# One edge column in sixteen looked up in a transposed SBUF table by ScalarE and VectorE

**Profile.** One profiled execution on the slowest core, in us unless ns is written; L12 is line 12 of the kernel. 1 busy time (PEld: TensorE's weight loads), 2 busy tenths in 40 slices (PEclk: granted clock), 3 DMA queues, 4 the chain that ended last, 5 costly groups with the idle time before them and its releaser, 6 DMA issues.

```text
span 12695.0 us, 138414 instructions
## 1 busy us (share of the span) xinstructions
PE 7046.1 (56%) x26735; PEld 5555.0 (44%) x26735; DVE 5481.1 (43%) x13723; ACT 1285.4 (10%) x4110; POOL 9494.8 (75%) x9989
## 2 busy tenths in 40 slices
PE   5455455455455533333333333347777777777777
PEld 4444444444444533333333333335555555555555
DVE  6555555555555333333333333343333333333332
ACT  1000000000000000000000000011111111111111
POOL 5777777777777677777777777767777777777777
PEclk6555555555555555555555555555555555555555
DMA  3333333333333333333333333333333333333333
GB/s 114 92 92 92 92 92 92 92 92 92 92 92 92 107 92 92 92 92 92 92 92 92 92 92 92 92 106 86 86 87 86 87 87 86 86 87 86 87 87 93
DMA packets 980877, 1162.54 MB, mean 92 GB/s; under 512 B 504974, under 2 KB 752752, under 8 KB 980602
## 3 DMA queue, kind: packets, MB, share of 16 engines
q0 software_dynamic: 319200, 490.93, 19.0%
q1 hardware_dynamic: 661546, 671.36, 15.7%
q10 hardware_dynamic: 112, 0.04, 0.0%
HBM read 651.86 MB, written 509.46 MB: 91 GB/s over the span
## 4 chain that ended last, share of the span: by engine, by line
POOL 37%; issue 32%; DMA 15%; DVE 14%; POOLq 1%; PE 0%; DVEq 0%; ACT 0%; ACTq 0%; SPq 0%
POOL rows_ring L453 36%; DMA rows_ring<-table,src_ring 15%; DVE state_ring L979 10%; DVE rows_ring L964 4%; POOL agg L488 2%; POOLq L263 0%; PE bank L543 0%; DVEq L963 0%; PE bank L518 0%; DVE act_t L858 0%; DMA agg<-running,row_ring 0%; DMA resid<-in_x 0%; POOLq L451 0%; DMA fix_vals<-running,fix_row 0%; DMA running<-fix_vals,fix_row 0%
## 5 line engine op out<-in xcount | busy, mean ns | idle before, releaser
L453 POOL DMA_INDIRECT rows_ring<-table,src_ring x9675 | 9176.8, 949 | 3046.9 <-issue 2733.9
L598 PE MATMUL bank<-w_edge_sb,attr_ring 32*128 32x96 f32 x12900 | 3149.2, 426 | 2465.1 <-DMA attr_ring<-in_ea 2464.0
L964 DVE TENSOR_TENSOR rows_ring<-bank,rows_ring 128x480 f32<-128x480 f32 x1935 | 1272.3, 658 | 6407.8 <-DMA rows_ring<-table,src_ring 6407.8
L598 PEld LDWEIGHTS bank<-w_edge_sb,attr_ring 32*128 32x128 f32 x12900 | 2841.6, 324 | 2707.8 <-issue 2617.0
L979 DVE SCALAR_TENSOR_TENSOR state_ring<-state_ring,keep_ring,rows_ring 128x96 f32<-128x96 f32 x9675 | 3110.7, 322 | 445.2 <-DVE rows_ring L964 126.5
L616 PE MATMUL bank<-attr_ring,w_h_sb 18*96 18x512 f32 x1290 | 1297.2, 1106 | 931.5 <-DMA attr_ring<-in_ea 929.3
L606 PE MATMUL bank<-lo_hot,hi_hot 128*98 128x128 bf16 x3225 | 496.1, 318 | 2017.8 <-DVE hi_hot L958 2017.8
L629 PE MATMUL bank<-w_e_sb,hid_ring 97*128 97x96 f32 x6450 | 1579.1, 432 | 0.0
L629 PEld LDWEIGHTS bank<-w_e_sb,hid_ring 97*128 97x128 f32 x6450 | 1423.7, 329 | 178.8 <-issue 178.8
L606 PEld LDWEIGHTS bank<-lo_hot,hi_hot 128*98 128x98 bf16 x3225 | 360.2, 194 | 2173.4 <-DVE hi_hot L958 2173.4
L761 ACT ACTIVATE keep_ring<-keep_mul,far_below 128x5 f32 (+1 forms) x1290 | 385.5, 299 | 7627.8 <-DVE state_ring L979 7627.0
(11 more groups left out here) (101 smaller groups left out, 1070.5 us busy)
## 6 DMA issues: line engine op xcount, KB each, us to landing
running<-state_ring SPq DMA_DIRECT2D x1935, 240.0 KB, 2.0
rows_ring<-table,src_ring POOLq DMA_INDIRECT x9675, 2.5
attr_ring<-in_ea SPq DMA_DIRECT2D x1290, 80.0 KB, 2.2
src_ring<-in_src SPq DMA_DIRECT2D x1935, 2.5 KB, 1.7
attr_ring<-in_ea SPq DMA_DIRECT2D x645, 45.0 KB
feat_dram<-feat_t SPq DMA_DIRECT2D x42, 336.0 KB, 3.5
prev_t<-feat_dram SPq DMA_DIRECT2D x42, 336.0 KB, 3.7
table<-store SPq DMA_DIRECT2D x28, 336.0 KB, 2.3
```

The lines of the kernel that those rows point to most:

```text
L453: pool.indirect_dma_start(rows_ring[:, r, c, :], None, table[k][:, :], bass.IndirectOffsetOnAxis(ap=src_ring[:, r, c:c + 1], axis=0),).the ...
L598: last = nc.tensor.matmul(term[r][:, c * D:c * D + D], attr_ring[0:DE0, r, c * P:c * P + P], w[:, :], start=True, stop=True)
L964: v.tensor_tensor(flat(rows_ring[:, r]), term[r][:, 0:BD], flat(rows_ring[:, r]), join).then_inc(combined[k], 1)
```

**Timings so far.**

| | before |
|---|---|
| time, median of 3 runs | 12,721.39 us (12,693.76 to 12,722.85) |
| profiled execution: time / span | 12,696.8 us / 12,695.0 us |
| POOL busy | 9,494.8 us (75%), 9,176.8 us of it in 9675 gathers of 949 ns |
| PE busy / DVE busy / ACT busy | 7,046.1 us (56%) / 5,481.1 us (43%) / 1,285.4 us (10%) |
| chain of waits, by engine | POOL 37%, issue 32%, DMA 15%, DVE 14% |
| one-hots of the first layer, five columns | 816 ns and 657 ns on VectorE |
| granted TensorE clock | 0.503 |

**Computes.**

```python
# layers 1 and 2 (x is h, then c1)
msg = x[src] @ W_msg + edge_attr_32 @ W_edge
agg = segment_max(msg, dst);  agg = where(isneginf(agg), 0, agg)
x   = leaky_relu(agg + x @ W_root + b)
# layer 3
w   = relu(edge_attr_17 @ W1.T + b1) @ W2.T + b2
agg = segment_sum(w * x[src], dst)
x   = relu(x @ Ws.T + bs + agg @ Wn.T + bn)
# around them: layernorm + relu before, residual adds after
```

**Patch.** Rounds have 16 columns (four batches of four) instead of 15 (three of five), which gives 202 rounds a layer, unrolled in pairs. The last column of each round isn't gathered: the node stage also leaves the table transposed in SBUF (`table_t`, 96 partitions by 12,544 nodes), the 128 source indices of that column are loaded into one partition, read into registers, and 128 single columns of `table_t` are copied into `look_t`, 96 by ScalarE and 32 by VectorE, a quarter of them in each batch of the round before. TensorE transposes the result, and ScalarE places it in `rows_ring`. To make room in SBUF the residual moves to DRAM, two large integer and float tiles go, and node rows are kept on chip instead of in DRAM.

```diff
-SB = 5
-RING = 3
+SB = 4
+RING = 4
+COLS = SB * RING
+LOOK = COLS - 1
+ACT_ROWS = 96
+ACT_PART = ACT_ROWS // RING
+DVE_PART = (P - ACT_ROWS) // RING
...
+        def gathers(r):
+            return SB - 1 if r == RING - 1 else SB
...
+            def load_idx(k, i, h):
+                sp.dma_start(look_idx[0:1, h, :], src[:, bass.ds(i * COLS + LOOK, 1)].rearrange("p o -> o p"),
+                             allow_slow_non_contiguous=True
+                             ).then_inc(idx_loaded[h], 16)
...
             def edge_phase(k):                                   # SyncE
+                def body(j, first, left):
+                    for h in range(2):
+                        i = j * 2 + h
+                        for r in range(RING):
...
+                            if r == (3 if first and h == 0 else 0) and h + 3 < 2 * left:
+                                sp.wait_ge(looked, k * ITERS + i + 2)
+                                sp.wait_ge(looked_v, k * ITERS + i + 2)
+                                load_idx(k, i + 3, 1 - h)
+                            if h + 1 < 2 * left:
+                                sp.wait_ge(gathered[k][r], (i + 1) * 16 * gathers(r))
+                                load_src(k, (i + 1) * RING + r, r)
+                                sp.wait_ge(hid_mm if k == 2 else term_ready[k], i * RING + r + 1)
+                                load_attr(k, (i + 1) * RING + r, r)
+                            sp.wait_ge(scanned[k], i * RING + r + 1)
+                            sp.dma_start(running_v[:, bass.ds((i * RING + r) * BD, BD)], flat(state_ring[:, r])
+                                         ).then_inc(dumped[r], 16)
...
+                def look_up(i, h, r, nth):                        # ScalarE
...
+                    _, nodes = nc.values_load_multi_w_load_instructions(
+                        look_idx[0:1, h, r * ACT_PART:(r + 1) * ACT_PART], engines=[mybir.EngineType.Activation],
+                        min_val=0, max_val=NPAD - 1, skip_runtime_bounds_check_because="every source is a node")
+                    for e, node in enumerate(nodes, r * ACT_PART):
+                        last = nc.scalar.copy(look_t[:, h, e:e + 1], table_t[:, bass.ds(node, 1)])
+                    if r == RING - 1:
+                        last.then_inc(looked, 1)
+                def place(i):
+                    act.wait_ge(look_turned, k * ITERS + i + 1)
+                    if not (isinstance(i, int) and i == 0):
+                        act.wait_ge(scanned[k], i * RING)
+                    nc.scalar.copy(rows_ring[:, RING - 1, SB - 1, :], look_ps[:, 0:D]).then_inc(look_placed, 1)
+                def body(j, first, left):
+                    for h in range(2):
+                        i = j * 2 + h
+                        keep(i, h, first)
+                        for r in range(RING):
+                            if k == 2:
+                                hidden(i, r, first and h == 0)
+                            if h + 1 < 2 * left:
+                                look_up(i + 1, 1 - h, r, j + h)
+                        place(i)
...
+                        for r in range(RING):                     # VectorE, round i
+                            b = i * RING + r
+                            if k == 0:
+                                one_hots(b, h, r, first and h == 0)
+                            if h + 1 < 2 * left:
+                                look_up(i + 1, 1 - h, r, j + h)   # as above: 8 rows, v.tensor_copy, then looked_v
+                            dve.wait_ge(term_ready[k], b + 1)
+                            dve.wait_ge(gathered[k][r], (i + 1) * 16 * gathers(r))
+                            if r == RING - 1:
+                                dve.wait_ge(look_placed, k * ITERS + i + 1)
+                            v.tensor_tensor(flat(rows_ring[:, r]), term[r][:, 0:BD], flat(rows_ring[:, r]), join
+                                            ).then_inc(combined[k], 1)
...
```

More of the change, by code:

```diff
@@ L224, in gnn_program @@
         PHASES = range(4)
-        rowidx_loaded = [[sem(f"node_rows_loaded_{k}_{q}") for q in range(NRING)] if k else None for k in PHASES]
+        x_loaded = {k: [sem(f"inputs_loaded_{k}_{q}") for q in range(NRING)] for k in (0, 2, 3)}
         agg_loaded = [[sem(f"aggregates_loaded_{k}_{q}") for q in range(NRING)] if k else None for k in PHASES]
@@ L237, in gnn_program @@
         feat_ready = {k: sem(f"features_ready_{k}") for k in (0, 1, 2)}
-        resid_kept = {2: sem("residual_kept_2")}
+        resid_stored = [sem(f"residual_stored_{q}") for q in range(NRING)]
         transposed = [sem(f"features_transposed_{k}") for k in PHASES]
@@ L258, in tile_cols, with pair_loop, in_layer @@
             return banks[k // HALF][:, (k % HALF) * D:(k % HALF) * D + D]
[L260 to L264, removed]
+        def pair_loop(eng, body):
+            body(0, True, PAIRS)
+            with eng.Fori(1, PAIRS - 2) as j:
+                body(j, False, PAIRS)
+            body(PAIRS - 2, False, 2)
+            body(PAIRS - 1, False, 1)
+        def in_layer(k, transfers):
+            return (transfers + k * ITERS) * 16
+        def gathers(r):
+            return SB - 1 if r == RING - 1 else SB
         def node_loop(eng, body):
@@ L300, in node_cols, with node_tiles, load_x @@
             return bass.ds((i * NRING + q) * (NB * D), NB * D)
+        def node_tiles(i, q):
+            return bass.ds((i * NRING + q) * NB, NB)
         @block.sync
         def _(sp):
+            def load_x(k, i, q, first):
+                if k == 0 and not first:
+                    sp.wait_ge(normed[0], (i - 1) * NRING + q + 1)
+                if k == 2 and not first:
+                    sp.wait_ge(node_act[2], (i - 1) * NRING + q + 1)
+                if k == 3 and not first:
+                    sp.wait_ge(store_ready[3], (i - 1) * NRING + q + 1)
+                if k == 3:
+                    sp.dma_start(flat(x_ring[:, q]), resid_dram[:, node_cols(i, q)]).then_inc(x_loaded[3][q], 16)
+                else:
+                    sp.dma_start(x_ring[:, q], x_v[:, node_tiles(i, q), :]).then_inc(x_loaded[k][q], 16)
             def node_phase(k):
                 def loads(i, q, first):
[L310 to L314, removed]
+                    if k == 0:
+                        load_x(k, i, q, first)
+                        return
                     if not first:
@@ L319, in loads @@
                                  ).then_inc(prev_loaded[k][q], 16)
+                    if k > 1:
+                        load_x(k, i, q, first)
                 def stores(i, q, first):
@@ L330, in stores @@
                     sp.wait_ge(feat_ready[2] if k == 2 else store_ready[k], i * NRING + q + 1)
-                    dest = out[:, node_cols(i, q)] if k == 3 else table_v[k][:, node_cols(i, q)]
+                    dest = (out_v if k == 3 else table_v[k])[:, node_tiles(i, q), :]
                     source = feat if k == 2 else store
-                    sp.dma_start(dest, flat(source[:, q])).then_inc(stored[k][q], 16)
+                    sp.dma_start(dest, source[:, q]).then_inc(stored[k][q], 16)
                 if k == 0:
-                    cut = NRING * NB * D
-                    sp.dma_start(resid[:, 0:cut], x[:, 0:cut]).then_inc(s_x_first, 16)
-                    sp.dma_start(resid[:, cut:NT * D], x[:, cut:NT * D]).then_inc(s_x_rest, 16)
+                    for q in range(NRING):
+                        loads(0, q, True)
                     sp.dma_start(dst_sb[:, :], bass.AP(tensor=dst.tensor, offset=0, ap=[[T, P], [1, T + 1]])
@@ L349, in node_phase, with after @@
                     sp.dma_start(running[P * T:P * T + 1, :], zeros[0:1, 0:D]).then_inc(s_zrow, 16)
-                    node_loop(sp, lambda i, first: [stores(i, q, first) for q in range(NRING)])
+                    def after(i, first, more):
+                        for q in range(NRING):
+                            if more:
+                                loads(i + 1, q, False)
+                            stores(i, q, first)
+                    after(0, True, True)
+                    with sp.Fori(1, NITERS - 1) as i:
+                        after(i, False, True)
+                    after(NITERS - 1, False, False)
                     return
[L352 to L356, removed]
                 for q in range(NRING):
                     sp.wait_ge(feat_stored[k - 1][q], 16 * NITERS)
+                if k == 3:
+                    for q in range(NRING):
+                        sp.wait_ge(resid_stored[q], 16 * NITERS)
                 if k > 1:
@@ L384, in edge_phase @@
             def edge_phase(k):
[L385 to L401, removed]
+                def body(j, first, left):
+                    for h in range(2):
+                        i = j * 2 + h
+                        for r in range(RING):
+                            if first and h == 0 and r == 2:
+                                sp.wait_ge(looked, k * ITERS + 1)
```

(208 more changed lines are left out.)

233 lines of the change are left out of this document (106 added, 127 removed).

**Effect.** The edit cost 17.1% of the run time.

| | before | after |
|---|---|---|
| time, median | 12,719.85 us (12,693.76 to 12,722.85) | 14,886.18 us (14,881.08 to 14,899.86) |
| ratio | | 1.171, 95% interval 1.169 to 1.173 |
| profiled span | 12,695.0 us | 14,879.4 us |
| gathers, GpSimd busy in them | 9675, 9,176.8 us | 9090, 8,621.5 us |
| VectorE / ScalarE busy | 5,481.1 / 1,285.4 us | 7,629.7 / 6,625.0 us |

A forecast was written before the change was run, and what follows sets the result against it. GpSimd was taken to bound the kernel in its edge loops, held up by SyncE's order: rounds of 21.6, 22.8 and about 23 us in the three layers gave 202 × 67.4 + 700 = 14,300 us, range 13,400 to 16,000.

The forecast's parts named there:

- 606 × 18.6 + 700 = 11,970 us if nothing stood in the way: Whole kernel: 606 rounds of 15 gathers at 18.6 us, plus about 700 us outside the edge loops.
- The chain from the last gather of the third batch to the first gather of the next round: Edge loops: steps from that gather's start until GpSimd can start the next round, put at 8.0 us.
- Gather to join: In that chain: the join starts 2.56 us after the third batch's last gather starts.
- Join and scan: In that chain: VectorE's join and four steps on the third batch, about 2.0 us.
- VectorE's eight lookups: In that chain: eight small copies with their register loads, put at 1.1 us.
- Indices to gather: In that chain: after SyncE issues the transfer, the source indices land after 1.7 us.
- work for 3.7 us: Edge loops: the work GpSimd has during the 8.0 us chain.
- its 21.6 us: Edge loops: one round without one-hots or hidden layer, the 8.0 us chain plus eleven more gathers.
- 22.8 us in the first layer with its one-hots: First layer's edge loop: one round takes 22.8 us, against 21.6 us without the one-hots.
- About 23 us: Third layer's edge loop: one round, with ScalarE's 96 lookups alternating with the hidden layer.
- ScalarE's lookups at some 0.16 us: Edge loops: time of each of ScalarE's 96 lookups a round, from a small copy recorded at 196 ns, overlapped.
- The risk that ScalarE alone sets the round: Upward risk in the third layer: at 0.25 us a lookup ScalarE's round alone is over 24 us.
- The strongest way to the other side: Edge loops: VectorE reaches its last lookups early enough, GpSimd is not starved, 11,970 us; faster by over 0.3% had 0.10.

**Why the prediction was right, and where its sum was short.**

The prediction was 14,300 us with slower as by far the likeliest side; measured were 14,886 us.

The main cause, as forecast: SyncE works in program order, and the change put a wait for the lookups of round i+1 at the head of its round i, ahead of the source indices that GpSimd needs to go on. VectorE ends those lookups only in the fourth batch of the same round. So GpSimd idled about 5 us a round (3,035 us in 606 rounds), and a round took 23.4 to 23.6 us where it had taken 18.8. With that wait and the transfer behind it moved to the fourth batch, and no other edit, the kernel took 12,057 us, a round 18.76 us, and GpSimd's idle time for source indices fell from 3,035 to 29 us. With the waits in place and the lookups replaced by one copy per engine and round it still took 14,244 us. So the order cost some 2,830 us (14,886 less 12,057; the kernel before differed by 17 us between the two series of runs), and it hid a gain: the rest of the change, lookups included, makes the kernel 5% faster than before (12,057 against 12,703 us).

Which half of the wait: with VectorE's half alone moved the kernel took 12,773 us. The first two layers were then at full pace (18.8 us a round). In the third, ScalarE's half alone still holds a round at 22.3 us: its lookups release SyncE, SyncE's edge attributes feed TensorE, and TensorE's hidden product lets ScalarE go on. The prediction did not see this loop; it spoke of ScalarE's load and of its lookups alternating with the hidden layer.

Point by point:

- "606 × 18.6 + 700 = 11,970 us if nothing stood in the way": 12,057 us with the wait moved. The round was 18.76 us and the rest 690 us. Before, the rest was 577 us (12,703 less 645 × 18.80); the prediction's round of 18.6 us was 0.2 short, and its 700 us took that in. Of the 111 us more, 83 us lie ahead of the first gather (184.1 against 100.8 us), in the first node stage; what costs them there was not taken apart.
- The chain from the last gather of the third batch to the first gather of the next round was put at 8.0 us and measured 9.63 us (7003.17 to 7012.80 in the second layer). Gather to join: 2.56 against 2.57. Join and scan: 2.0 against 1.98. VectorE's eight lookups: 1.1 against 1.37 (0.42 us of register loads, 0.95 us of copies). SyncE: 0.61 against 1.10, since 0.25 us pass from the last copy to its first transfer and that one holds it 0.85 us. Indices to gather: 1.7 against 2.61, since the landing (1.71 us) was counted and the 0.76 us that GpSimd lets pass behind it was not. The last two, 1.4 of the 1.6 us, are the step that made the sum short: handovers between engines were priced at nothing.
- Beside these 8.0 us the prediction set "work for 3.7 us", three gathers. From the start of the third batch's last gather, where the chain begins, GpSimd has four, 5.0 us of work. The sum does not suffer: its 21.6 us are the chain and eleven gathers, as it should be.
- "22.8 us in the first layer with its one-hots": 23.5 against 23.4 in the second. The one-hots hardly showed, since the register loads ran under them and the copies behind them were faster (0.57 us for eight, not 0.95).
- "About 23 us" in the third layer, from ScalarE's lookups alternating with the hidden layer: 23.6, only 0.2 above the second. The wait that held SyncE at the head of its round ended with VectorE's lookups there too (127 times in 3,000 us), so the reason given for this term did not set the time.
- That the sum fell only 4% short is therefore partly luck. Without one-hots and hidden layer a round was put at 21.6 us and took 23.4; the 1.2 and 1.4 us added for them in the first and third layer, of which 0.1 and 0.2 showed, made up for part of it. With only the 0.1 and 0.2 us the sum would have been 202 × 65.1 + 700 = 13,850 us, 7% short.
- ScalarE's lookups at some 0.16 us: 24 take 1.40 + 2.32 = 3.72 us, 0.155 us each. The risk that ScalarE alone sets the round did not come true: 96 of them need 14.9 us.
- The strongest way to the other side, that GpSimd is not starved, is what the moved wait made true, not the change.

**To carry to other kernels.**

When work is moved off a full engine, read in program order what the queue that feeds that engine now waits for: a wait placed at the head of a round, for work that another engine ends late in the same round, turns a run-ahead loop into a chain. Look for it as idle time of the busiest engine put down to a small load, then ask which wait stood ahead of that load's issue. Place waits that protect a buffer needed two rounds later behind the transfers needed at once, and price each handover between engines with its own row.

**What the runs showed of the hardware that was not expected.**

What a lookup by register costs, in the kernel after: ScalarE copies 24 columns of 96 by 1 in 2.32 us, 97 ns apart, though one is recorded at 187 ns. Ahead of them it stands idle 1.40 us, while one instruction loads the 24 registers; that makes 58 ns a register. VectorE does eight in 0.95 us after 0.42 us of idle time, while its eight registers are loaded. In the first layer the load runs under other work: in this passage it is recorded from 2505.7 us on for 0.6 us, while VectorE ends a scan and builds the first of two one-hots, and the eight copies start without a gap behind the second and take 0.57 us.

```profile
2506.49 0.56 DVE L1106 TENSOR_TENSOR hi_hot<-digit_ring,bank 128x392 bf16<-128x392 int32 x1
2506.97 0.57 DVE L1122 COPY look_t<-table_t 96x1 f32 x8
```

The 19,392 small float copies on VectorE did not slow GpSimd: a gather took 946 ns with the wait moved, 949 ns before, the gap before it stayed 0.30 us, and one that started together with eight such copies (at 6012.38 us, with the wait moved) took 0.95 us. The Trainium skill, page "SBUF — State Buffer", section "SBUF: two separate sides", warns that a VectorE copy in a mode with two ports, which it says float32 copies between SBUF tiles trigger, locks GpSimd out of writing descriptors; with copies of one element per partition no run here shows that.

The granted TensorE clock was 1.00 (2.4 GHz) in the first layer of the kernel after and 0.50 (1.2 GHz) in the others; in the kernel before it was 0.50 in the first layer too. In the kernel after it fell between 5,000 and 5,050 us, in the node stage behind the first layer, in whose transposes and products TensorE was busy 40.0 us of these 50. It did not show in the rounds: with the wait moved the first layer took 18.75 us a round at 1.00, the second 18.77 us at 0.50.
